# Reordering the casts, low parts and maxima that feed the attention scores, in an eight-core cross-attention and MoE kernel

## The chip, the cores and the metric

The kernel runs on all 8 cores of one Trainium2 chip. Each core computes 256 of the 2048 tokens and needs nothing from the others. The metric is the device time in microseconds (us) of the slowest core. A profiled execution also gives, for each core, a span from its first to its last instruction; all times of a trace below count from the start of that core's span.

## The reference

`x` is (1, 2048, 256) and the context `ctx_768` is (1, 1601, 192); attention has one softmax over all 1601 keys, with the scale of a head of 32. The FFN has two shared and six routed experts and two rounds.

```python
def xattn(x, y):                       # x: layernormed tokens, y: context
    q = x @ Wq + bq
    k = y @ Wk + bk
    v = y @ Wv + bv
    attn = softmax((q @ k.T) / sqrt(32), axis=-1)
    return (attn @ v) @ Wo + bo

x = x + tanh(g_xattn) * xattn(layernorm(x), ctx_768)
x = x + tanh(g_ffn) * ffn(layernorm(x))
```

## The kernel before, in words

Each core holds its 256 tokens as two tiles of 128 (t = 0, 1). The score of a token against all keys is computed without building the keys: the query is multiplied by the key weights first, which gives `zt` (192 context columns and bias rows, by 256 tokens), and `zt` is multiplied by the context, which lies transposed in `yk` with the columns 0 to 127 in one part (A against Y) and 128 to 191 in another (B against YB).

Matrix products of scores, values and FFN run in a rounded type, and accuracy is kept by splitting an operand in a rounded high part and a low part that is raw minus high. For the context this takes, for each of four key blocks b of 400 to 402 keys:

- a cast of the raw part Y (128 partitions x 400): GpSimd at line 434 for blocks 0 and 1, ScalarE at line 497 for blocks 2 and 3;
- a cast of the raw part YB into two places (64 x 800): GpSimd at line 436 for blocks 0 and 1, ScalarE at line 499 for 2 and 3;
- two subtractions on VectorE, `context_low_a` (line 683, 128 x 400) and `context_low_b` (line 688, 64 x 400). I call them low a0 to a3 and low b0 to b3. Both read their two inputs from SBUF.

The query part goes the same way: `keys_high` on ScalarE (line 521) casts the three parts A, B and E (extra rows) of `zt` out of PSUM, and `keys_low` on VectorE (line 696) makes the low part of A, called A_LO, and of E.

TensorE then makes eight score blocks (t, b), each of five passes (line 1079): 40 matmuls. `SCORE_ORDER` sets the order of the blocks and `PASSES` that of the passes; block 0 is done for both tiles together. VectorE takes the maximum of each block (`bank_max`, line 710), joins the four of a tile (line 715), scales and negates (line 718), and ScalarE's exponent of that tile can start (line 533). TensorE then transposes the probabilities (line 1100) and multiplies them by the natural rows of the context (`yn`, lines 1113 and 1117), whose high part ScalarE casts (`rows_high`, line 503) and whose low part GpSimd subtracts (line 446) after all of low b0 to b3. Behind that come the output projection, a layernorm and the FFN, which the change does not touch.

The order of the work on each engine is the order in which the instructions are written; there is no scheduler. Semaphores tie the engines: `y_hi[b]` counts the casts of block b (1 after Y, 2 after YB), `z_act` the casts of `zt`, `y_lo` and `yb_lo` the low parts, `s_mm` the finished score blocks. Transfers are all issued by SyncE (SP) in one sequence: tokens, two parts of the attention weights, context blocks 0 to 3 (`ld_y`, `ld_yb`), the natural rows in two transfers (line 376), the other attention weights and then the FFN's. Ahead of all, TensorE multiplies a constant tile some times (`keep_warm(WARM_START)`, line 999).

The order of VectorE's instructions around the scores is written out in these lines:

```python
context_low_a(0)
keys_low(A, slice(0, P), A_LO)
context_low_b(0)
keys_low(E, slice(0, ONE_LO + 1), E)
for b in (1, 2, 3):
    context_low_a(b)
    context_low_b(b)
```

and after them `bank_max(t, 0)` to `bank_max(t, 3)` and `neg_max(t)` for t = 0, then t = 1.

Of the kernel before, what the change touches and what calls it, by code (L numbers as in the profile page):

```python
# [33 lines left out]
KB = (KEYS + P - 1) // P  # L34
YN_HALF = (range(0, 7), range(7, KB))
SW = KEYS // 4
# [16 lines left out]
Y, YB, Y_LO, YE = 0, 1, 2, 3  # L53
PASSES = ((A, Y), (A_LO, Y), (A, Y_LO), (E, YE), (B, YB))
ONE_LO, ONE_HI = 64, 96
HI, LO = 0, 1
SUM_COL = DC
# [81 lines left out]
def build(nc, x, ctxT, ctxB, ctx, w_att, b_q, b_o, w_ffn, cols, rows, w_router, b_down, norm_rows, out):  # L139
    with ExitStack() as stack:  # L140
# [11 lines left out]
        def sem(name):  # L152
            return stack.enter_context(nc.semaphore(name))
# [133 lines left out]
        ld_yb = [sem(f"ld_yb{b}") for b in range(len(SB))]  # L287
        ld_yn = [sem(f"ld_yn{h}") for h in range(2)]
        ld_w = [[sem(f"ld_w{s}_{m}") for m in range(WMATS[s])] for s in range(WSETS)]
# [39 lines left out]

        def yn_half(v, h):  # L330
            return v[:, YN_HALF[h][0]:YN_HALF[h][-1] + 1, :]

# [24 lines left out]
        def _(sp):  # L357
# [16 lines left out]
            context_block(3)  # L374
            for h in range(2):
                sp.dma_start(yn_half(yn_raw[:, :, LO, :], h), yn_half(ctx, h)).then_inc(ld_yn[h], 16)
            attention_weights(2)
# [28 lines left out]
        def _(pool):  # L406
# [36 lines left out]
            pool.wait_ge(yb_lo, len(SB))  # L443
            for h in range(2):
                pool.wait_ge(yn_split_hi, h + 1)
                nc.gpsimd.tensor_tensor(yn_half(yn[:, :, LO, :], h), yn_half(yn_raw[:, :, LO, :], h), f(yn_half(yn[:, :, HI, :], h)),
                                        ALU.subtract).then_inc(yn_split_lo, 1)
# [45 lines left out]
        def _(act):  # L493
            def context_high(b):
                lo, hi = SB[b]
                act.wait_ge(ld_y[b], 16)
                nc.scalar.copy(yk[:, Y, lo:hi], raw_block(b)[:, 0]).then_inc(y_hi[b], 1)
                act.wait_ge(ld_yb[b], 16)
                nc.scalar.copy(yk[0:DR, YB::2, lo:hi], raw_block(b)[0:DR, 1:2].broadcast_to([DR, 2, hi - lo])).then_inc(y_hi[b], 1)

            def rows_high(h):
                act.wait_ge(ld_yn[h], 16)
                nc.scalar.copy(yn_half(yn[:, :, HI, :], h), yn_half(yn_raw[:, :, LO, :], h)).then_inc(yn_split_hi, 1)

# [14 lines left out]
            def keys_high(part):  # L519
                act.wait_ge(z_mm, part + 1)  # L520
# [32 lines left out]

            rows_high(1)
            exponent(0)
# [103 lines left out]
        def _(dve):  # L659
# [25 lines left out]
            def context_low_b(b):  # L685
                lo, hi = SB[b]
                dve.wait_ge(y_hi[b], 2)
                nc.vector.tensor_tensor(yk[DR:P, YB, lo:hi], raw_block(b)[0:DR, 1], f(yk[0:DR, YB, lo:hi]),  # L688
                                        ALU.subtract).then_inc(yb_lo, 1)
# [4 lines left out]
            def keys_low(part, rows_, column):  # L694
                dve.wait_ge(z_act, part + 1)
# [279 lines left out]
        def _(pe):  # L975
# [64 lines left out]
            for c in range(C):  # L1040
                pe.wait_ge(q_act if c == 0 else q_dve, 1)
                for part in (A, B, E):
# [17 lines left out]
            def scores(t, b, which):  # L1060
                lo, hi = SB[b]
                for n in which:
                    left, right = PASSES[n]
                    if t == 0:
                        if b == 0 and n == 0:
                            pe.wait_ge(z_act, 1)
                        if b == 0 and left in (A_LO, E):
                            pe.wait_ge(z_dve, {A_LO: 1, E: 2}[left])
                        if b == 0 and left == B:
                            pe.wait_ge(z_act, 2)  # L1070
                        if n == 0:
                            pe.wait_ge(y_hi[b], 1)
                        if right == Y_LO:
                            pe.wait_ge(y_lo, b + 1)
                        if right == YB:
                            pe.wait_ge(yb_lo, b + 1)
                        if right == YE:
                            pe.wait_ge(y_hi[b], 2)
                    m = nc.tensor.matmul(ps[:, SCORE[t][b], 0:hi - lo], zt[:, left, t * P:t * P + P], yk[:, right, lo:hi],
# [23 lines left out]
            def value_product(t, i):  # L1103
# [3 lines left out]
                if t == 0:  # L1107
                    for h in range(2):
                        if TGRP[i][-1] in YN_HALF[h]:
                            pe.wait_ge(yn_split_lo, h + 1)  # L1110
# [230 lines left out]
```

## Time and profile before

| what | value |
|---|---|
| median of 3 runs | 119.21 us (119.08 to 119.27) |
| the profiled execution: its time | 119.29 us |
| the profiled execution: span of the slowest core (core 1) | 117.5 us |
| spans of the 8 cores | 115.9 to 117.5 us |
| busy on core 1: TensorE | 109.6 us (93%) |
| VectorE | 83.2 us (71%) |
| ScalarE | 69.9 us (59%) |
| GpSimd | 47.8 us (41%) |

The profiled execution's own time is 0.08 us above the median, and 1.8 us above the span of its slowest core. A busy share is an average over the whole span; a stretch is read from the chain of waits (what each step waited for last, in order of time) and from the timelines of the engines in that stretch. In a timeline a row has the start, the duration, the engine, the source line, the operation, and in brackets the idle time of that engine just before it with what ended it. The queue rows of SP (SPq) are the issuing of transfers, not the transfers.

### The profile page before, as it was taken

To read this page: it belongs to the slowest core of one execution; us is meant where nothing else is said; L and a number is where in the kernel's file an instruction comes from. 1 tells how busy PE (TensorE), PEld (TensorE's weight loads), DVE (VectorE), ACT (ScalarE), POOL (GpSimd) and SP (SyncE) were. 2 spreads that over 40 slices of the span, in tenths; PEclk is the share of its full clock that TensorE was granted. 3 is DMA by queue.
4 is the path that set the end of the run, shared out by engine and by line. 5 is a ranking of instruction groups with operands and counts; after the bars stand their busy time and mean duration, and the time that the engine had idled before them with its cause. 6 is when DMAs were issued, how large, how long until landed. Compare 5 with 4: busy or idle time off the path is not lost.

```text
span 117.5 us, 2321 instructions; the slowest of 8 cores (115.9 to 117.5 us)
## 1 busy us (share of the span) xinstructions
PE 109.6 (93%) x812; PEld 103.2 (88%) x812; DVE 83.2 (71%) x216; ACT 69.9 (59%) x156; POOL 47.8 (41%) x61
## 2 busy tenths in 40 slices
PE   5899999699999999999999999999999999999940
PEld 5556899599997999999999999979999999999930
DVE  0333499964678718969976878762896988588892
ACT  3202593996599768987857647322575754544530
POOL 7438307984079899999224126120000000000220
PEclk9999999999999999999999999999999999999999
DMA  2999996999999200000000000000000000000002
GB/s 70 212 234 253 301 278 151 271 256 282 316 338 378 70 8 0 0 0 6 0 0 0 0 6 0 0 3 0 6 0 0 0 0 6 0 3 0 0 0 89
DMA packets 7401, 10.38 MB, mean 88 GB/s; under 512 B 1095, under 2 KB 3806, under 8 KB 7390
## 3 DMA queue, kind: packets, MB, share of 16 engines
q1 hardware_dynamic: 7242, 10.23, 29.9%
q8 instruction: 6, 0.10, 0.3%
q14 instruction: 5, 0.04, 0.2%
q10 hardware_dynamic: 148, 0.02, 0.1%
HBM read 9.98 MB, written 0.26 MB: 87 GB/s over the span
## 4 chain that ended last, share of the span: by engine, by line
PE 73%; DVE 12%; ACT 5%; DMA 4%; issue 3%; POOLq 1%; SPq 0%; POOL 0%; ACTq 0%; DVEq 0%
PE ps L979 50%; PE ps L1113 4%; DMA wa<-w_att 4%; PE ps L999 4%; PE ps L1100 3%; PE ps L1117 2%; DVE yk L688 2%; PE ps L1022 2%; DVE bmax L710 2%; PE ps L1044 2%; PE ps L1014 2%; PE ps L1056 1%; DVE yk L683 1%; ACT prob L533 1%; ACT sg L601 1%
## 5 line engine op out<-in xcount | busy, mean ns | idle before, releaser
L466 POOL TENSOR_TENSOR w_lo<-w_raw,w_hi 128x512 fp32r<-128x512 f32 x22 | 27.8, 1293 | 17.3 <-ACT w_hi L507 17.3
L824 DVE SCALAR_TENSOR_TENSOR h_lo<-ps,colp,h_hi 128x256 fp32r<-128x256 f32 x32 | 14.0, 478 | 9.0 <-ACT h_hi L593 8.9
L601 ACT ACTIVATE sg<-ps,colp 128x256 f32<-128x256 f32 x32 | 13.4, 472 | 7.2 <-PE ps L979 7.1
L593 ACT ACTIVATE h_hi<-ps,colp 128x256 fp32r<-128x256 f32 x32 | 13.5, 473 | 7.1 <-PE ps L979 6.7
L979 PE MATMUL ps<-h_hi,w_hi 128*128 128x256 f32 x64 | 16.9, 287 | 0.1
L979 PE MATMUL ps<-xT_hi,w_hi 128*128 128x256 f32 x64 | 17.0, 288 | 0.0
L979 PE MATMUL ps<-xT_hi,w_lo 128*128 128x256 f32 x64 | 16.7, 283 | 0.0
L979 PE MATMUL ps<-h_hi,w_lo 128*128 128x256 f32 x64 | 16.5, 280 | 0.0
L486 POOL TENSOR_TENSOR a_lo<-aa,a_hi 128x256 fp32r<-128x256 f32 x2 | 1.5, 744 | 33.5 <-ACT a_hi L612 33.4
L979 PE MATMUL ps<-w_hi,a_hi 128*128 128x256 f32 x56 | 14.5, 280 | 0.0
L979 PE MATMUL ps<-w_lo,a_hi 128*128 128x256 f32 x56 | 14.4, 280 | 0.0
L836 DVE SCALAR_TENSOR_TENSOR ps<-ps,colp,sg 128x256 f32<-128x256 f32 x24 | 10.6, 487 | 4.5 <-ACT sg L601 4.4
L979 PE MATMUL ps<-xT_lo,w_hi 128*128 128x256 f32 x64 | 12.9, 283 | 0.0
L507 ACT CAST w_hi<-w_raw 128x512 fp32r<-128x512 f32 x22 | 12.8, 623 | 0.0
L979 PE MATMUL ps<-h_lo,w_hi 128*128 128x256 f32 x64 | 12.7, 279 | 0.0
L979 PEld LDWEIGHTS ps<-h_hi,w_hi 128*128 128x128 f32 x64 | 12.1, 188 | 0.5 <-DVE a_lo L848 0.3
L979 PEld LDWEIGHTS ps<-xT_hi,w_lo 128*128 128x128 f32 x64 | 12.2, 190 | 0.0
L979 PEld LDWEIGHTS ps<-xT_hi,w_hi 128*128 128x128 f32 x64 | 12.2, 190 | 0.0
L979 PEld LDWEIGHTS ps<-h_hi,w_lo 128*128 128x128 f32 x64 | 12.1, 189 | 0.0
L618 ACT CAST a_hi<-ps 128x512 fp32r<-128x512 f32 x12 | 7.0, 587 | 7.3 <-DVE ps L836 7.3
L979 PE MATMUL ps<-w_hi,a_lo 128*128 128x256 f32 x56 | 11.2, 280 | 0.0
L979 PEld LDWEIGHTS ps<-w_lo,a_hi 128*128 128x128 f32 x56 | 10.6, 188 | 0.0
(157 smaller groups left out, 241.2 us busy)
## 6 DMA issues: line engine op xcount, KB each, us to landing
w_raw<-w_ffn SPq DMA_DIRECT2D x22, 256.0 KB, 8.5
wa<-w_att SPq DMA_DIRECT2D x3, 256.0 KB, 9.1
yn_raw<-ctx SPq DMA_DIRECT2D x1, 672.0 KB, 8.5
y_raw<-ctxT SPq DMA_DIRECT2D x3, 200.0 KB, 7.2
yn_raw<-ctx SPq DMA_DIRECT2D x1, 576.0 KB, 9.5
wa<-w_att SPq DMA_DIRECT2D x1, 320.0 KB, 6.7
y_raw<-ctxB SPq DMA_DIRECT2D x3, 100.0 KB, 7.1
x_in<-x SPq DMA_DIRECT2D x1, 256.0 KB, 3.2
```

What stands on the lines that cost most here:

```text
L466: nc.gpsimd.tensor_tensor(w_lo[s][:, mat(m)], w_raw[s][:, mat(m)], f(w_hi[s][:, mat(m)]), ALU.subtract).then_inc(w_split_lo[s], 1)
L507: nc.scalar.copy(w_hi[s][:, mat(m)], w_raw[s][:, mat(m)]).then_inc(w_split_hi[s], 1)
L593: nc.scalar.activation(h_hi[:, n % 2, c, :], ps[:, H_BANKS[n % 3], c * TOK:c * TOK + TOK], ACT.Identity, bias=colp[:, BU + C * k + c:BU + ...
L601: nc.scalar.activation(sg[:, n % 2, c, :], ps[:, G_BANKS[n % 2], c * TOK:c * TOK + TOK], ACT.Silu, bias=colp[:, BG + C * k + c:BG + C * k ...
L618: nc.scalar.copy(a_hi[:, m % 3], activations(r, k)).then_inc(a_act, C)
L688: nc.vector.tensor_tensor(yk[DR:P, YB, lo:hi], raw_block(b)[0:DR, 1], f(yk[0:DR, YB, lo:hi]), ALU.subtract).then_inc(yb_lo, 1)
L824: nc.vector.scalar_tensor_tensor(out=h_lo[:, n % 2, c, :], in0=ps[:, H_BANKS[n % 3], c * TOK:c * TOK + TOK], scalar=colp[:, BU + C * k + c ...
L836: nc.vector.scalar_tensor_tensor(out=dst, in0=ps[:, H_BANKS[n % 3], c * TOK:c * TOK + TOK], scalar=colp[:, BU + C * k + c:BU + C * k + c + 1],
L979: last = nc.tensor.matmul(dst, left, right, start=(start and i == 0), stop=(stop and i == len(pairs) - 1))
L999: nc.tensor.matmul(ps[:, bank, 0:WARM], warm_rows[:, 0:P], warm_rows[:], start=True, stop=True)
L1100: m = nc.tensor.transpose(ps[:, SCORE[t][i], n * P:n * P + P], prob[t][:, kb * P:kb * P + P], ident[:])
L1113: nc.tensor.matmul(ps[:, U_BANK[t], 0:2 * DC], pT_hi[t][:, kb * P:kb * P + P], yn[:, kb, :, :].rearrange("p h d -> p (h d)"), start=(kb == ...
```

## The change

Five things are written in another order or in other pieces:

1. VectorE does low b0 and low a1 right after low a0, ahead of A_LO; low b3 comes after the first maximum.
2. The cast of YB for block 0 goes from GpSimd to ScalarE, between ScalarE's copy of the query and its casts of `zt`; GpSimd casts Y of blocks 0 and 1 and then YB of block 1. The YB casts get a semaphore of their own for each block, `yb_hi[b]`.
3. The parts of `zt` are made and cast in the order A, E, B. The passes of a score block put (A, Y_LO) ahead of (A_LO, Y).
4. `SCORE_ORDER` does blocks 1, 2 and 3 of tile 0 before those of tile 1.
5. The natural rows come in three transfers, casts and subtractions (6, 3 and 4 of the 13 row groups) in place of two (7 and 6), and `WARM_START` is 12 in place of 11.

```diff
-YN_HALF = (range(0, 7), range(7, KB))
+YN_PART = (range(0, 6), range(6, 9), range(9, KB))
...
-PASSES = ((A, Y), (A_LO, Y), (A, Y_LO), (E, YE), (B, YB))
+PASSES = ((A, Y), (A, Y_LO), (A_LO, Y), (E, YE), (B, YB))
+Z_ORDER = (A, E, B)
...
-SCORE_ORDER = [(0, 0), (1, 0), (0, 1), (1, 1), (0, 2), (0, 3), (1, 2), (1, 3)]
+SCORE_ORDER = [(0, 0), (1, 0), (0, 1), (0, 2), (0, 3), (1, 1), (1, 2), (1, 3)]
...
-WARM_START, WARM_GAP, WARM_NORM = 11, 3, 16
+WARM_START, WARM_GAP, WARM_NORM = 12, 3, 16
...
+        yb_hi = [sem(f"yb_hi{b}") for b in range(len(SB))]
...
             for b in (0, 1):
                 lo, hi = SB[b]
                 pool.wait_ge(ld_y[b], 16)
                 nc.gpsimd.tensor_copy(yk[:, Y, lo:hi], raw_block(b)[:, 0]).then_inc(y_hi[b], 1)
-                pool.wait_ge(ld_yb[b], 16)
-                nc.gpsimd.tensor_copy(yk[0:DR, YB::2, lo:hi], raw_block(b)[0:DR, 1:2].broadcast_to([DR, 2, hi - lo])).then_inc(y_hi[b], 1)
+            lo, hi = SB[1]
+            pool.wait_ge(ld_yb[1], 16)
+            nc.gpsimd.tensor_copy(yk[0:DR, YB::2, lo:hi], raw_block(1)[0:DR, 1:2].broadcast_to([DR, 2, hi - lo])).then_inc(yb_hi[1], 1)
...
-            keys_high(A)
-            keys_high(B)
-            keys_high(E)
-            context_high(2)
-            context_high(3)
+            context_high_b(0)
+            for part in Z_ORDER:
+                keys_high(part)
+            for b in (2, 3):
+                context_high_a(b)
+                context_high_b(b)
             rows_high(0)
+            rows_high(1)
...
-            rows_high(1)
+            rows_high(2)
             exponent(0)
...
             context_low_a(0)
+            context_low_b(0)
+            context_low_a(1)
             keys_low(A, slice(0, P), A_LO)
-            context_low_b(0)
             keys_low(E, slice(0, ONE_LO + 1), E)
-            for b in (1, 2, 3):
-                context_low_a(b)
-                context_low_b(b)
+            context_low_b(1)
+            context_low_a(2)
+            context_low_b(2)
+            context_low_a(3)
...
-            for t in range(TILES):
-                for b in range(len(SB)):
-                    bank_max(t, b)
-                neg_max(t)
+            bank_max(0, 0)
+            context_low_b(3)
+            for b in range(1, len(SB)):
+                bank_max(0, b)
+            neg_max(0)
+            for b in range(len(SB)):
+                bank_max(1, b)
+            neg_max(1)
```

What this does to the order on VectorE, from low a0 to the scaled maximum of tile 0. The 128x400 rows of `yk` are low a, the 64x400 rows low b, the `zt` rows A_LO (128 partitions) and E (65). Before:

```order
L683 TENSOR_TENSOR yk<-y_raw,yk 128x400
L696 TENSOR_TENSOR zt<-ps,zt 128x256
L688 TENSOR_TENSOR yk<-y_raw,yk 64x400
L696 TENSOR_TENSOR zt<-ps,zt 65x256
L683 TENSOR_TENSOR yk<-y_raw,yk 128x400
L688 TENSOR_TENSOR yk<-y_raw,yk 64x400
L683 TENSOR_TENSOR yk<-y_raw,yk 128x400
L688 TENSOR_TENSOR yk<-y_raw,yk 64x400
L683 TENSOR_TENSOR yk<-y_raw,yk 128x402
L688 TENSOR_TENSOR yk<-y_raw,yk 64x402
L710 TENSOR_REDUCE bmax<-ps 128x1 x4
L718 TENSOR_SCALAR negm<-rmax,score_scale 128x1
```

And with the change:

```order
L691 TENSOR_TENSOR yk<-y_raw,yk 128x400
L696 TENSOR_TENSOR yk<-y_raw,yk 64x400
L691 TENSOR_TENSOR yk<-y_raw,yk 128x400
L704 TENSOR_TENSOR zt<-ps,zt 128x256
L704 TENSOR_TENSOR zt<-ps,zt 65x256
L696 TENSOR_TENSOR yk<-y_raw,yk 64x400
L691 TENSOR_TENSOR yk<-y_raw,yk 128x400
L696 TENSOR_TENSOR yk<-y_raw,yk 64x400
L691 TENSOR_TENSOR yk<-y_raw,yk 128x402
L720 TENSOR_REDUCE bmax<-ps 128x1
L696 TENSOR_TENSOR yk<-y_raw,yk 64x402
L720 TENSOR_REDUCE bmax<-ps 128x1 x3
```

Two lows (b0 and a1) now stand ahead of the A_LO row and seven instructions instead of nine lie between it and the last three maxima; the number of instructions is the same.

On GpSimd, the casts of the context (128x400 is Y, 64x2x400 is YB) and the first work behind them. Before:

```order
L434 CAST yk<-y_raw 128x400
L436 CAST yk<-y_raw 64x2x400
L434 CAST yk<-y_raw 128x400
L436 CAST yk<-y_raw 64x2x400
L439 AFFINE_SELECT tri<-tri 128x36
```

And with the change, where one YB cast is gone and the Y cast of block 1 comes directly after that of block 0:

```order
L436 CAST yk<-y_raw 128x400 x2
L439 CAST yk<-y_raw 64x2x400
L442 AFFINE_SELECT tri<-tri 128x36
L445 MEMSET wp 128x2 x2
L449 TENSOR_TENSOR yn<-yn_raw,yn 128x6x192
```

On ScalarE, from the copy of the query on; the added row is the cast of YB of block 0, ahead of the three casts of `zt`:

```order
L523 COPY q_102<-ps 128x256
L505 CAST yk<-y_raw 64x2x400
L527 CAST zt<-ps 128x256 x3
L500 CAST yk<-y_raw 128x400
L505 CAST yk<-y_raw 64x2x400
```

Before, the three casts of `zt` came directly after that copy.

## Rows read from the trace of the kernel before

**Rows 1.** Spans and granted clocks of cores: the slowest and two others.

```profile
core 1: 117.5 us, clock 0.998
core 2: 116.3 us, clock 0.993
core 4: 117.0 us, clock 0.997
```

**Rows 2.** Chain that ended last on core 1, 13 to 23 us: start, us, what.

```profile
13.71 0.57 DVE yk L688
...
17.67 0.57 DVE yk L688
...
18.28 2.03 DVE bmax L710 x4
...
20.77 1.45 ACT prob L533 x2
...
22.36 1.61 PE ps L1100 x13
```

**Rows 3.** By line and by tile, core 1: ns (min/median/max), first and last start.

```profile
L1079 PE MATMUL ps<-yk,zt x40: 337/345/529, 13.3 to 20.9; 128*128 128x400 f32 x30, 128*128 128x402 f32 x10
...
L499 ACT CAST yk<-y_raw x2: 860/862/863, 14.4 to 15.6; 64x800 fp32r<-64x800 f32 x1, 64x804 fp32r<-64x804 f32 x1
```

**Rows 4.** Timeline of core 1: VectorE, then GpSimd, then ScalarE.

```profile
11.11 0.56 DVE L683 TENSOR_TENSOR yk<-y_raw,yk 128x400 fp32r<-128x400 f32 x1
13.26 0.42 DVE L696 TENSOR_TENSOR zt<-ps,zt 128x256 fp32r<-128x256 f32 x1 [1.58 <-ACT zt L521]
...
10.69 0.52 POOL L434 CAST yk<-y_raw 128x400 fp32r<-128x400 f32 x1
11.15 1.23 POOL L436 CAST yk<-y_raw 64x800 fp32r<-64x800 f32 x1
...
12.85 1.24 ACT L521 CAST zt<-ps 128x256 fp32r<-128x256 f32 x3 [2.15 <-PE ps L1044]
```

**Rows 5.** Timeline of core 4: VectorE, then GpSimd.

```profile
10.85 1.66 DVE L683 TENSOR_TENSOR yk<-y_raw,yk 128x400 fp32r<-128x400 f32 x1 [0.16 <-POOL yk L434]
12.75 0.42 DVE L696 TENSOR_TENSOR zt<-ps,zt 128x256 fp32r<-128x256 f32 x1 [0.24 <-ACT zt L521]
...
10.77 0.85 POOL L436 CAST yk<-y_raw 64x800 fp32r<-64x800 f32 x1
11.56 0.51 POOL L434 CAST yk<-y_raw 128x400 fp32r<-128x400 f32 x1
12.03 1.19 POOL L436 CAST yk<-y_raw 64x800 fp32r<-64x800 f32 x1
```

**Rows 6.** Timeline of core 2: VectorE, then GpSimd.

```profile
9.98 1.19 DVE L683 TENSOR_TENSOR yk<-y_raw,yk 128x400 fp32r<-128x400 f32 x1 [0.15 <-POOL yk L434]
11.90 0.42 DVE L696 TENSOR_TENSOR zt<-ps,zt 128x256 fp32r<-128x256 f32 x1 [0.73 <-ACT zt L521]
...
9.90 0.85 POOL L436 CAST yk<-y_raw 64x800 fp32r<-64x800 f32 x1
10.96 0.59 POOL L434 CAST yk<-y_raw 128x400 fp32r<-128x400 f32 x1 [0.22 <-DMA y_raw<-ctxT]
11.77 0.85 POOL L436 CAST yk<-y_raw 64x800 fp32r<-64x800 f32 x1 [0.22 <-DMA y_raw<-ctxB]
```

**Rows 7.** Timeline of core 1: natural rows, issued by SP, cast by ScalarE, subtracted by GpSimd.

```profile
7.16 1.42 SPq L376 DMA_DIRECT2D yn_raw<-ctx x2
16.37 2.37 ACT L503 CAST yn<-yn_raw 128x1344 fp32r<-128x1344 f32 x2
18.33 5.68 POOL L446 TENSOR_TENSOR yn<-yn_raw,yn 128x1344 fp32r<-128x1344 f32 x2 [5.64 <-DVE yk L688]
```

**Rows 8.** Timeline of TensorE on core 1: transposes of the tokens, value products of the third group.

```profile
4.12 1.09 PE L1008 MATMUL ps<-ident,x_in 128*128 128x128 f32 x4 [0.22 <-DMA x_in<-x]
25.51 0.70 PE L1113 MATMUL ps<-yn,pT_hi 128*128 128x384 f32 x3
```

More of the change, by code:

```diff
@@ L287, in build @@
         ld_yb = [sem(f"ld_yb{b}") for b in range(len(SB))]
-        ld_yn = [sem(f"ld_yn{h}") for h in range(2)]
+        ld_yn = [sem(f"ld_yn{h}") for h in range(len(YN_PART))]
         ld_w = [[sem(f"ld_w{s}_{m}") for m in range(WMATS[s])] for s in range(WSETS)]
@@ L328, in raw_block, with yn_part @@
             return y_raw[:, 2 * lo:2 * hi].rearrange("p (h n) -> p h n", h=2)
-        def yn_half(v, h):
-            return v[:, YN_HALF[h][0]:YN_HALF[h][-1] + 1, :]
+        def yn_part(v, h):
+            return v[:, YN_PART[h][0]:YN_PART[h][-1] + 1, :]
         def attended(t):
@@ L374, in _ @@
             context_block(3)
-            for h in range(2):
-                sp.dma_start(yn_half(yn_raw[:, :, LO, :], h), yn_half(ctx, h)).then_inc(ld_yn[h], 16)
+            for h in range(len(YN_PART)):
+                sp.dma_start(yn_part(yn_raw[:, :, LO, :], h), yn_part(ctx, h)).then_inc(ld_yn[h], 16)
             attention_weights(2)
@@ L443, in _ @@
             pool.wait_ge(yb_lo, len(SB))
-            for h in range(2):
+            for h in range(len(YN_PART)):
                 pool.wait_ge(yn_split_hi, h + 1)
-                nc.gpsimd.tensor_tensor(yn_half(yn[:, :, LO, :], h), yn_half(yn_raw[:, :, LO, :], h), f(yn_half(yn[:, :, HI, :], h)),
+                nc.gpsimd.tensor_tensor(yn_part(yn[:, :, LO, :], h), yn_part(yn_raw[:, :, LO, :], h), f(yn_part(yn[:, :, HI, :], h)),
                                         ALU.subtract).then_inc(yn_split_lo, 1)
@@ L493, in _, with context_high_a @@
         def _(act):
-            def context_high(b):
+            def context_high_a(b):
                 lo, hi = SB[b]
@@ L497, in context_high, with context_high_b @@
                 nc.scalar.copy(yk[:, Y, lo:hi], raw_block(b)[:, 0]).then_inc(y_hi[b], 1)
+            def context_high_b(b):
+                lo, hi = SB[b]
                 act.wait_ge(ld_yb[b], 16)
-                nc.scalar.copy(yk[0:DR, YB::2, lo:hi], raw_block(b)[0:DR, 1:2].broadcast_to([DR, 2, hi - lo])).then_inc(y_hi[b], 1)
+                nc.scalar.copy(yk[0:DR, YB::2, lo:hi], raw_block(b)[0:DR, 1:2].broadcast_to([DR, 2, hi - lo])).then_inc(yb_hi[b], 1)
             def rows_high(h):
                 act.wait_ge(ld_yn[h], 16)
-                nc.scalar.copy(yn_half(yn[:, :, HI, :], h), yn_half(yn_raw[:, :, LO, :], h)).then_inc(yn_split_hi, 1)
+                nc.scalar.copy(yn_part(yn[:, :, HI, :], h), yn_part(yn_raw[:, :, LO, :], h)).then_inc(yn_split_hi, 1)
             def set_high(s, m):
@@ L519, in keys_high @@
             def keys_high(part):
-                act.wait_ge(z_mm, part + 1)
+                act.wait_ge(z_mm, Z_ORDER.index(part) + 1)
                 nc.scalar.copy(zt[:, part, :], ps[:, Z_BANKS[part], 0:TOK]).then_inc(z_act, 1)
-            keys_high(A)
-            keys_high(B)
-            keys_high(E)
-            context_high(2)
-            context_high(3)
+            context_high_b(0)
[4 more added lines that the diff above has]
+                context_high_b(b)
             rows_high(0)
+            rows_high(1)
             def exponent(t):
@@ L686, in context_low_b @@
                 lo, hi = SB[b]
-                dve.wait_ge(y_hi[b], 2)
+                dve.wait_ge(yb_hi[b], 1)
                 nc.vector.tensor_tensor(yk[DR:P, YB, lo:hi], raw_block(b)[0:DR, 1], f(yk[0:DR, YB, lo:hi]),
@@ L694, in keys_low @@
             def keys_low(part, rows_, column):
-                dve.wait_ge(z_act, part + 1)
+                dve.wait_ge(z_act, Z_ORDER.index(part) + 1)
                 nc.vector.tensor_tensor(zt[rows_, column, :], ps[rows_, Z_BANKS[part], 0:TOK], f(zt[rows_, part, :]),
@@ L1041, in _ @@
                 pe.wait_ge(q_act if c == 0 else q_dve, 1)
-                for part in (A, B, E):
+                for part in Z_ORDER:
                     start = WK + c * KW + {A: 0, B: P, E: P + DR}[part]
@@ L1069, in scores @@
                         if b == 0 and left == B:
-                            pe.wait_ge(z_act, 2)
+                            pe.wait_ge(z_act, Z_ORDER.index(B) + 1)
                         if n == 0:
@@ L1077, in scores @@
                         if right == YE:
-                            pe.wait_ge(y_hi[b], 2)
+                            pe.wait_ge(yb_hi[b], 1)
                     m = nc.tensor.matmul(ps[:, SCORE[t][b], 0:hi - lo], zt[:, left, t * P:t * P + P], yk[:, right, lo:hi],
@@ L1107, in value_product @@
                 if t == 0:
-                    for h in range(2):
-                        if TGRP[i][-1] in YN_HALF[h]:
+                    for h in range(len(YN_PART)):
+                        if TGRP[i][-1] in YN_PART[h]:
                             pe.wait_ge(yn_split_lo, h + 1)
```

## The prediction, made before the changed kernel was run

> **What bounds the kernel now.** I read the chain of waits of the slowest core first. From the low part of A on (13.26 us) it runs on VectorE without a break: seven lows of the context with that of E between them, four maxima, the joining and scaling, then the exponent at 20.77 [rows 2, 4]. The reader is to see that each step there starts within 0.04 us of the end of the one before: the lows are 0.57 us long and 0.61 apart (17.67 to 18.28) [rows 2]. Only at 22.36 does the chain go back to TensorE.
>
> Then I asked whether TensorE could be the real limit. Its 40 score passes start from 13.3 to 20.9, at most 0.195 us apart on the mean, each 0.345 long [rows 3]. Tile 0 needs six blocks in the old order and the maxima come later than the blocks, so in this stretch VectorE's own queue decides.
>
> Third, the idle time. VectorE does nothing for 1.58 us before A_LO, ScalarE nothing for 2.15 us before its casts of `zt` [rows 4]. The change moves two lows into the first gap and a cast into the second.
>
> Fourth, the other cores, since the time is that of the slowest. From the start of A_LO to the end, core 1 takes 117.5 - 13.26 = 104.24, core 4 117.0 - 12.75 = 104.25, core 2 116.3 - 11.90 = 104.40 [rows 1, 4 to 6]. What comes behind A_LO is rigid; cores differ in when A_LO starts. So the question is two-fold: how much shorter is the chain behind A_LO, and does A_LO still start when it did.
>
> **The change part by part.**
>
> *Behind A_LO.* Low b0 and low a1 leave the chain: 2 x 0.60 = 1.20 us. No instruction comes in; low b3 only changes place with the first maximum. One wait could show: low b2 needs ScalarE's YB cast of block 2, which on core 1 starts at 14.4 and lasts 0.86 [rows 3], so ends at 15.27. Of the 5.02 us from A_LO to the first maximum (13.26 to 18.28), A_LO takes 0.45 (to 13.71) and the seven lows 4.23, which leaves 0.34 for E [rows 2, 4]. So VectorE gets to low b2 at 13.26 + 0.45 + 0.34 + 2 x 0.60 = 15.25, a delay of 0.02 to 0.05. I take -1.17.
>
> *Is tile 0 ready for its maxima?* It now needs 25 passes; the last starts by 13.3 + 24 x 0.195 = 18.0 and ends by 18.3. By the new queue the maximum of block (0, 3) starts at 19.8 (18.28 + 3 x 0.51, from the row of four in 2.03) - 1.17 = 18.6 [rows 2, 3]. Low b3 ends near 17.65, before its pass. All 40 passes are out by 21.1 and the transposes would start at 22.36 - 1.17 = 21.2. So TensorE's work covers nothing away and hides nothing up to this gain, but not much more would be had: about 0.1 us.
>
> *Ahead of A_LO.* This is where I expect the change to give something back. VectorE's lows and GpSimd's casts can hold each other up. On core 4 low a0 takes 1.66 us, on core 2 1.19, on core 1 0.56 [rows 4 to 6]. On core 2 it starts 0.08 after a GpSimd cast that lasts until 10.75 and ends 0.42 after that. On core 4 it outlasts two casts, to 12.07, and ends 0.44 later. The other way round, the YB cast on core 1, issued 0.04 after low a0 began, takes 1.23 in place of the 0.85 of an undisturbed one [rows 4, 5]. Before, one low ran beside these casts. Now three do, and A_LO waits behind them on VectorE, with all that follows.
>
> Core 1: low a0 11.11 to 11.67 as before; the YB cast of block 1 waits for it as before and ends at 12.38 [rows 4]; low b0, ready at 11.7, gets through 0.42 later, at 12.80; low a1 12.83 to 13.40; A_LO at 13.43 in place of 13.26: +0.17.
>
> Core 4: the Y cast of block 0 ends near 10.82, so low a0 runs 10.85 to 11.41, now undisturbed, as GpSimd's YB cast of block 0 is gone. Block 1 has landed by 11.56 [rows 5]; its Y cast is done between 11.8 and 12.05. If low b0 comes next (12.2 to 12.5), the YB cast ends at 13.05 to 13.3 and low a1 0.42 later: A_LO at 13.5 to 13.75. If the YB cast comes next, low b0 ends at 13.2 and low a1 at 13.8. I take 13.65 in place of 12.75: +0.90.
>
> So core 1 would end at 117.5 - 1.17 + 0.17 = 116.50 and core 4, now the slowest, at 117.0 - 1.17 + 0.90 = 116.73. Span 117.5 to 116.73: **-0.77 us**. The bounds: no conflict at all, -1.17; low b0 and a1 both behind both casts on core 4, A_LO at 13.9, -0.52; a core with still later context than these, up to no gain.
>
> The Trainium skill, page "SBUF — State Buffer", section "Who interferes with whom", says that a VectorE instruction with two SBUF inputs and a GpSimd instruction that reads SBUF exclude each other, and that the second is blocked until the first has finished. The rows above differ: the one held up ends 0.42 us after the other in place of a whole 0.56. By the page's rule A_LO on core 4 would start near 14.0 and the gain would be 0.45 us, 118.76 on the median; I go by the rows.
>
> *ScalarE's added cast* (0.86, rows 3) fits in its 2.15 us gap, and the casts behind it are the same [rows 4]. If YB of block 0 landed over 1.2 us after ScalarE asks for it, the casts of `zt` would be late; on core 4 it had landed by 10.77 [rows 5], so the cast would end by 11.65, against A_LO's old start at 12.75. Cost: nothing.
>
> *Natural rows.* Same bytes, one more issue on SP: some 0.7 us (1.42 for two), ahead of the other attention weights, `rowp` and the FFN weights on that queue [rows 7]. The value products are not held: the subtractions, 5.68 us in all and starting 0.5 to 1 us sooner than 18.33, finish part 0 after 2.6 us and part 1 after 3.9, at about 22; the third group's product was at 25.51 [rows 7, 8]. The casts end near 18.8, before the exponent at 19.6. If that cover were gone it would cost what it is late, one for one; I count nothing.
>
> *One warm-up matmul*: TensorE sat idle 0.22 us for the tokens on core 1 [rows 8], and the matmul fits there; on a core whose tokens come sooner it can cost up to about 0.2, before the gap ahead of A_LO. Bounds 0 and +0.2; I take 0.
>
> *The order A, E, B and the passes*: E's cast comes earlier than its use by more than before, B's use is at the end of block 0. Nothing on the chain.
>
> **Sum.** 119.29 - 0.77 = 118.52 for the profiled execution, which stands 0.08 over the median; on the median 119.21 - 0.77, **118.45 us**.
>
> **The rivals.**
>
> 1. *The lows fit in the gap everywhere.* Low a0 to A_LO leaves 13.26 - 11.11 = 2.15 us on core 1 for three lows of 0.60 [rows 4]. For: GpSimd has a cast less there, and the context may land sooner. Against: rows 5 and 6, where even one low was held up for 0.6 to 1.1 us. Time: 119.21 - 1.17 = 118.04.
>
> 2. *The hold-up eats nearly all.* For: on core 2 the casts of block 1 wait for their transfers (10.96 and 11.77) [rows 6]; a1 would come behind the YB cast, at 12.65 + 0.42 = 13.1, and A_LO at 13.15 in place of 11.90, +1.25 on that core. On a core that is also late from the start, this leaves 0 to 0.4. Against: core 2 is an early one (116.3). Time: 118.85 to 119.2, say 119.05.
>
> 3. *Slower.* The same mechanism past its break-even: low a1 ends later than 13.26 + 1.17 = 14.43 on some core. That needs block 1's YB cast to end after 14.0, thus its transfer at 13.1; the latest YB of block 1 here was in by 12.03 [rows 5]. If such a core comes up 0.2 to 0.5 later, 119.4 to 119.7. It decides on where the transfers of that run stand, not on the code.
>
> 4. *The change does not do what it says*: low b2 or a3 waits for ScalarE instead, so that the chain moves over to ScalarE's casts. ScalarE's last context cast starts at 15.6 and ends at 16.5 [rows 3], low b3 needs it at 17.0 (15.25 + 2 x 0.60 + one maximum): slack of 0.5. I give it no chance of its own.
>
> **How the numbers follow.** Forecast (gain 0.45 to 1.0) 0.56; rival 1 (gain over 1.0) 0.27; rival 2 0.13; rival 3 0.04. A measurement of this kernel can tell about 0.2%, 0.24 us, from no change. All of the forecast and rival 1, and about half of rival 2, is a gain over that: faster 0.89. Same: the other half of rival 2, 0.07. Slower 0.04. The range takes in rival 1 with 0.1 us of what TensorE would still allow, 117.95, and goes up into rival 2 to 118.90; outside lie about 0.05 below and 0.12 above.
>
> **What would show it.** In the changed profile: low b0 and a1 ahead of A_LO, five instructions on VectorE between A_LO and the first maximum in place of eight; from A_LO's start to the exponent 6.34 us in place of 20.77 - 13.26 = 7.51 on core 1 [rows 2, 4]; from A_LO's start to the end about 103.1 on every core. Right if VectorE's lows beside GpSimd's casts last over 0.6 us on the slowest core and the idle time before its A_LO is gone. Wrong towards rival 1 if VectorE still sits idle before A_LO on all cores; wrong altogether if A_LO to exponent is not shorter by about 1.2 us, or if TensorE waits for `yn` or for weights later on.

## The result and the profile after

The changed kernel takes 117.94 us in the median of 4 runs (117.76 to 117.99), the kernel before 119.24 beside it (119.08 to 120.02). The ratio is 0.9875, with an interval of 0.9831 to 0.9919: faster by 1.30 us. Forecast were 118.45 and a range from 117.95 to 118.90, so the direction was right, the gain was larger than the forecast's 0.77, and the time fell 0.01 under the range. (Five single runs of 128.7 to 130.7 us, of several kernels, in which cores of one die show a granted clock near 0.82, are left out below.)

The spans of two cores, in the profiled execution of the changed kernel:

```profile
core 1: 115.1 us, clock 0.996
core 2: 116.2 us, clock 1.000
```

The slowest core is now core 2 with 116.2; before it was core 1 with 117.5 [rows 1]. The chain of waits of core 2, from A_LO to the exponent (start, duration, engine, tile, line):

```profile
13.28 0.66 DVE zt L704 x2
13.98 0.57 DVE yk L696
...
16.36 0.48 DVE bmax L720
16.88 0.57 DVE yk L696
17.48 1.55 DVE bmax L720 x3
19.49 1.45 ACT prob L541 x2
```

Between A_LO and the first maximum there are now four lows of the context where rows 2 and 4 had seven; low b3 (16.88) stands between the first maximum and the other three, and these run back to back (three in 1.55), so TensorE is ready when they are. From the start of A_LO (13.20 in the timeline) to the exponent it is 6.29 us, against 7.51 on core 1 before. On the eight cores it is 6.29 to 6.35, forecast 6.34; A_LO to the end of the span is 103.0 to 103.2, forecast 103.1. Behind A_LO the prediction held to a few hundredths in this execution.

Ahead of A_LO, the timeline of core 2 (ScalarE's cast of YB, GpSimd's cast, three lows, the casts of `zt`, A_LO with E's low):

```profile
10.39 0.86 ACT L505 CAST yk<-y_raw 64x800 fp32r<-64x800 f32 x1
...
10.80 0.85 POOL L439 CAST yk<-y_raw 64x800 fp32r<-64x800 f32 x1 [0.18 <-DMA y_raw<-ctxB]
10.89 1.18 DVE L691 TENSOR_TENSOR yk<-y_raw,yk 128x400 fp32r<-128x400 f32 x1
...
12.11 0.57 DVE L696 TENSOR_TENSOR yk<-y_raw,yk 64x400 fp32r<-64x400 f32 x1
...
12.64 1.24 ACT L527 CAST zt<-ps 128x256 fp32r<-128x256 f32 x3 [1.39 <-PE ps L1058]
12.71 0.58 DVE L691 TENSOR_TENSOR yk<-y_raw,yk 128x400 fp32r<-128x400 f32 x1
13.20 0.74 DVE L704 TENSOR_TENSOR zt<-ps,zt 128x256 fp32r<-128x256 f32 x2
```

The hold-up is there: low a0 begins 0.09 behind a GpSimd cast and takes 1.18, ending 0.42 after the cast, the same 0.42 as in rows 6. But it hardly costs anything on this core. In the profiled execution of before A_LO started 0.40 to 0.41 behind the start of the casts of `zt` [rows 4]; here it is 13.20 - 12.64 = 0.56, so it is 0.16 late, where the forecast had +0.90 for the slowest core. Below, "late" is always this distance less 0.40. On the eight cores A_LO is 0.06 to 0.39 late.

Why is core 2 the slowest? TensorE's matmuls at the start, core 2 first and then core 1 (the x4 at L1028 are those of the sums, behind them the first four projections):

```profile
5.45 1.87 PE L1028 MATMUL ps<-wa,minus 128*2 128x256 f32 x4 [0.19 <-DMA wa<-w_att]
7.24 1.13 PE L1036 MATMUL ps<-xn_t,wa 128*128 128x256 f32 x4
...
5.19 1.02 PE L1028 MATMUL ps<-wa,minus 128*2 128x256 f32 x4
6.14 1.13 PE L1036 MATMUL ps<-xn_t,wa 128*128 128x256 f32 x4
```

On core 2 the four take 1.87 us, on core 1 1.02: they run at about half the rate. I call such a core slow-starting. A_LO starts 1.20 later on core 2 than on core 1: 0.26 of this is the start of these four matmuls, 0.84 their duration and 0.10 the hold-up of the lows. In the profiled execution of before four of eight cores had 1.86 to 1.87 there; in that of the changed kernel only core 2 has. The same matmuls before, on core 1, the slowest, and on core 2:

```profile
5.42 1.87 PE L1014 MATMUL ps<-wa,minus 128*2 128x256 f32 x4 [0.21 <-DMA wa<-w_att]
...
5.04 1.12 PE L1014 MATMUL ps<-wa,minus 128*2 128x256 f32 x4
```

### The profile page after: what moved, and what is told of

Same layout as the page of the kernel before. It is cut to its first block, busy times and chain, and to the rows that moved or that the text cites. A ratio compares the mean times of both kernels' runs of the same rounds, so it can differ in the third digit from the quotient of the medians.

```text
span 116.2 us, 2326 instructions; the slowest of 8 cores (114.8 to 116.2 us)
## 1 busy us (share of the span) xinstructions
PE 109.4 (94%) x813; PEld 103.3 (89%) x813; DVE 83.8 (72%) x216; ACT 70.8 (61%) x158; POOL 47.3 (41%) x61
## 4 chain that ended last, share of the span: by engine, by line
PE 72%; DVE 13%; ACT 4%; DMA 4%; issue 3%; POOLq 1%; SPq 0%; POOL 0%; ACTq 0%; DVEq 0%
PE ps L993 51%; PE ps L1127 4%; DMA wa<-w_att 4%; PE ps L1013 4%; PE ps L1114 3%; DVE yk L691 2%; PE ps L1131 2%; DVE yk L696 2%; DVE bmax L720 2%; PE ps L1036 2%; PE ps L1028 2%; PE ps L1070 1%; ACT prob L541 1%; ACT sg L609 1%; PE ps L1270 1%
```

## The experiments

Two questions stood open: why the hold-up cost so little, and where the rest of the gain comes from. The theories: **H**, the hold-up of the lows decides when A_LO starts on the slowest core; **F** (rival 1), it does not, the lows fit in the gap there; **L**, the two lows are all of the gain; **W**, the twelfth warm-up matmul has a share, as TensorE comes to its full rate sooner. Each kernel is the changed kernel with one edit, if not said otherwise. Times are medians in us (lowest to highest, runs). Where an expectation speaks of a late-clock core, that is a slow-starting one. The kernels ran in four sets, in the order in which they stand here (four, four, the next two headings, the last two), each with runs of the kernel before on the same chip. The changed kernel itself ran again only in the first set. The times of the kernel before fall into two groups (last section); the medians of the lower one are 119.0 to 119.25 in the four sets, so a comparison of kernels from different sets is good to about 0.2.

**The changed kernel again.**

> The changed kernel itself, timed beside the experiments of this group. All theories: 117.9 us, 1.3 below the kernel before.

117.81 (117.71 to 117.96, 6); kernel before beside it 119.55 (118.78 to 121.02, 17). The slowest core is core 6, slow-starting with 1.87, and there A_LO is not late at all:

```profile
11.90 0.58 DVE L691 TENSOR_TENSOR yk<-y_raw,yk 128x400 fp32r<-128x400 f32 x1
12.45 1.24 ACT L527 CAST zt<-ps 128x256 fp32r<-128x256 f32 x3 [1.39 <-PE ps L1058]
12.85 0.85 DVE L704 TENSOR_TENSOR zt<-ps,zt 128x256 fp32r<-128x256 f32 x2 [0.37 <-ACT zt L527]
```

VectorE has done all three lows and sits idle for 0.37. The cores on which A_LO is 0.53 and 0.56 late (4 and 7) have `zt` a full 1.0 sooner. So in this execution F holds.

**More work for GpSimd: the YB cast of block 0 back on GpSimd.**

```diff
 for b in (0, 1):  # GpSimd
     ... cast Y of block b
+    ... cast YB of block b
-... cast YB of block 1
...
-context_high_b(0)  # ScalarE
```

> The changed kernel with the cast of YB of block 0 back on GpSimd, between the Y casts of blocks 0 and 1, so that four casts stand beside the three lows. Hold-up: A_LO on the slowest core 0.4 to 1.0 us behind its cast of zt, 118.3 to 118.9. Fit: 117.9.

117.93 (117.83 to 118.27, 5). GpSimd and VectorE of core 7, with ScalarE's casts of `zt`:

```profile
10.03 0.85 POOL L438 CAST yk<-y_raw 64x800 fp32r<-64x800 f32 x1
10.11 1.65 DVE L689 TENSOR_TENSOR yk<-y_raw,yk 128x400 fp32r<-128x400 f32 x1 [0.59 <-POOL yk L436]
...
11.18 1.24 ACT L526 CAST zt<-ps 128x256 fp32r<-128x256 f32 x3 [2.15 <-PE ps L1056]
11.29 1.19 POOL L438 CAST yk<-y_raw 64x800 fp32r<-64x800 f32 x1
11.80 1.10 DVE L694 TENSOR_TENSOR yk<-y_raw,yk 64x400 fp32r<-64x400 f32 x1
...
13.43 0.74 DVE L702 TENSOR_TENSOR zt<-ps,zt 128x256 fp32r<-128x256 f32 x2
```

A_LO is 1.85 late here (13.43 - 11.18 - 0.40), far more than the forecast's 0.90, and in this execution, the longest of the five with 118.27, core 7 is the slowest by 0.2. But it is a core with an early `zt` (sums in 1.02). On three of the four slow-starting cores A_LO is 0.00 to 0.08 late, and they end at 115.8 to 115.9; on the fourth it is 0.60. So the hold-up falls mostly on cores that have time to lose, and the median hardly moves; but where it takes more than that time, as on core 7 with its 116.5, it costs some 0.6. H's 118.3 to 118.9 is missed all the same.

**Less work for GpSimd: the YB cast of block 1 on ScalarE too, the mask `tri` later.**

```diff
-... cast YB of block 1, affine_select of tri  # GpSimd, tri now at the end
...
 context_high_b(0)  # ScalarE
+context_high_b(1)
```

> The changed kernel with the cast of YB of block 1 moved from GpSimd to ScalarE (between the cast of YB of block 0 and those of zt) and GpSimd's affine_select of tri moved behind its work on the natural rows, so that only two 0.52 us casts on GpSimd stand beside the three lows. Hold-up: A_LO starts within 0.05 us of ScalarE's cast of zt on every core (0.05 to 0.38 before), 117.6 to 117.8. Fit: 117.9, no change.

117.93 (117.87 to 118.21, 6). No low is held up now; core 2, the slowest:

```profile
11.96 0.57 DVE L689 TENSOR_TENSOR yk<-y_raw,yk 128x400 fp32r<-128x400 f32 x1
12.51 1.24 ACT L524 CAST zt<-ps 128x256 fp32r<-128x256 f32 x3 [0.63 <-PE ps L1056]
12.91 0.85 DVE L702 TENSOR_TENSOR zt<-ps,zt 128x256 fp32r<-128x256 f32 x2 [0.38 <-ACT zt L524]
```

A_LO is at most 0.11 late on any core, and nothing is gained, as F expected. But from the exponent to the end this kernel takes 96.9 to 97.0 on every core in place of the control's 96.6 to 96.8 (see the last section), so the hold-up that is left in the changed kernel can cost its median up to about 0.2, and this run alone doesn't tell that from nothing.

**Eleven warm-up matmuls.**

```diff
-WARM_START, WARM_GAP, WARM_NORM = 12, 3, 16
+WARM_START, WARM_GAP, WARM_NORM = 11, 3, 16
```

> The changed kernel with 11 warm-up matmuls, as before, in place of 12. Theory warm-up (the twelfth matmul brings TensorE's faster clock sooner on most cores, and part of the gain is its): 118.2 to 118.5, and three or more cores on which the four matmuls of the weight sums take 1.8 us. Theories hold-up (VectorE's lows and GpSimd's casts block each other ahead of A_LO, which gives back part of 1.2 us) and fit (the lows fit in idle time and nothing is given back): 117.9 within 0.15, as the slowest core waits for something else than the tokens.

118.16 (117.58 to 120.58, 12): 0.35 over the control; nine of the twelve runs lie above all of the control's, three inside or below its range. Five of eight cores have sums of 1.86 or 1.87. On the slowest, core 5, both causes meet: sums of 1.87, and A_LO 0.42 late. This speaks for W.

**The kernel before with twelve.**

```diff
-WARM_START, WARM_GAP, WARM_NORM = 11, 3, 16
+WARM_START, WARM_GAP, WARM_NORM = 12, 3, 16
```

> The kernel before with one thing of the change, twelve warm-up matmuls in place of eleven. Theory W (the twelfth matmul takes away the late-clock cores, and with them a part of the median of before): the times of before spread less, no single core's span over 117.7 us, median 118.9 to 119.2, 0.1 to 0.6 us under the kernel before. Theory L (all of the gain is the two lows that leave the chain behind A_LO): 119.1 to 119.5, the same as the kernel before, with the same single long cores. If the twelfth matmul itself holds the first transposes: slower by up to 0.2 us.

118.82 (118.31 to 119.00, 11). The kernel before, run in turn with it, gave 118.60 to 121.01 in 28 runs, 16 of them at 119.87 or more; the ratio of the two, with the seven longest of these left out, is 0.9949 (0.9912 to 0.9985). This alone is 0.42 under the 119.24 of the result. Against the twelve runs of before that stayed under 119.5 here (median 119.0) it is 0.2, against the median of all 28 (119.98) 1.2: what the matmul is worth hangs on how often the long runs come. W holds, L falls.

**The two lows back behind A_LO.**

```diff
 context_low_a(0)
+keys_low(A, slice(0, P), A_LO)
 context_low_b(0)
-context_low_a(1)
-keys_low(A, slice(0, P), A_LO)
 keys_low(E, slice(0, ONE_LO + 1), E)
+context_low_a(1)
```

> The changed kernel, with the lows of b0 and a1 put back behind A_LO and all else of the change kept. Theory L (two lows of 0.60 us each leave the chain from A_LO to the exponent, and nothing of note is given back ahead of A_LO): 118.9 to 119.1 us, 1.1 to 1.2 over the changed kernel's 117.8 to 117.9, and 7.4 to 7.6 us from A_LO to the exponent on every core. The forecast's own sum (0.40 us of this given back ahead of A_LO by the hold-up of VectorE's lows beside GpSimd's casts): only 0.7 to 0.8 over the changed kernel, 118.6 to 118.7, with A_LO right behind its cast here.

118.83 (118.58 to 118.97, 12). On core 5, the slowest:

```profile
12.65 0.42 DVE L704 TENSOR_TENSOR zt<-ps,zt 128x256 fp32r<-128x256 f32 x1 [1.58 <-ACT zt L527]
```

The idle 1.58 of rows 4 is back, A_LO to the exponent is 7.51 to 7.54 on every core, and A_LO is late nowhere. Against the 117.81 of the control and the 117.95 of the kernel with the natural rows in two parts (below, from the same set), the two lows are worth 0.88 to 1.02. That lies between the two expectations: of the 1.17 behind A_LO some 0.15 to 0.3 is given back, neither nothing nor 0.40. And this kernel, which has every part of the change but the lows, equals the kernel before with twelve (118.82) to 0.01: casts, passes, order of A, E, B, natural rows and score order are together worth nothing that these runs can tell.

**The score blocks in the old order.**

```diff
-SCORE_ORDER = [(0, 0), (1, 0), (0, 1), (0, 2), (0, 3), (1, 1), (1, 2), (1, 3)]
+SCORE_ORDER = [(0, 0), (1, 0), (0, 1), (1, 1), (0, 2), (0, 3), (1, 2), (1, 3)]
```

> The changed kernel with the score blocks in the order of before, tile 1's block 1 fourth instead of sixth. If tile 0's last block then comes one TensorE block (five passes) later and the maximum of it waits: 118.4 to 118.7 us, 0.5 to 0.8 over the changed kernel, with the idle time ahead of the last maxima of tile 0 put down to PE. If the lows on VectorE are what ends last there and TensorE has time to spare: 117.8 to 118.0, no change.

118.62 (118.19 to 119.68, 12): +0.7 to +0.8. VectorE and the exponent on core 4, the slowest of the profiled execution:

```profile
12.09 1.19 DVE L691 TENSOR_TENSOR yk<-y_raw,yk 128x400 fp32r<-128x400 f32 x1 [0.41 <-POOL yk L436]
...
13.21 0.74 DVE L704 TENSOR_TENSOR zt<-ps,zt 128x256 fp32r<-128x256 f32 x2
...
17.48 1.27 DVE L720 TENSOR_REDUCE bmax<-ps 128x1 f32<-128x400 f32 x2
19.13 0.57 DVE L720 TENSOR_REDUCE bmax<-ps 128x1 f32<-128x401 f32 x1 [0.37 <-PE ps L1093]
```

The last maximum waits 0.37 for TensorE and the two ahead of it take 1.27, where 0.51 apart they would take 1.08; A_LO to the exponent is 6.94 to 6.99 on all cores. So the order of the score blocks earns nothing of its own, but without it most of the gain of the lows would have gone into this wait. Core 4 also shows the forecast's own case: slow-starting (sums 1.87) with a context cast so late that low a1 is held up for 1.19, and A_LO 0.55 late. It happens, but on one only of the three slow-starting cores of this execution; on the other two A_LO is 0.10 and 0.11 late.

**The natural rows in two parts.**

```diff
-YN_PART = (range(0, 6), range(6, 9), range(9, KB))
+YN_PART = (range(0, 7), range(7, KB))
...
 rows_high(0)  # ScalarE
-rows_high(1)
...
-rows_high(2)
+rows_high(1)
```

> The changed kernel with the natural rows in two transfers and casts, as in the kernel before, the second cast behind the first and ahead of the exponent. The forecast's price for the three parts is 0: 117.8 to 118.0 us, the second cast ends by 18.4 on most cores and the exponent waits for the negative maximum. Rival: the second part lands at 17.5 to 18 us on some cores and its longer cast ends after the negative maximum, the exponent comes up to 0.3 us late there: 118.0 to 118.2.

117.95 (117.76 to 119.72, 6). On two cores, 2 and 4, the exponent starts right behind the second cast with no idle time; these are not the slowest. The price of nothing holds. But the slowest, core 1 with 116.1, shows the hold-up, with sums of only 1.40; its casts of `zt`, low a1 and A_LO:

```profile
11.65 1.24 ACT L527 CAST zt<-ps 128x256 fp32r<-128x256 f32 x3 [0.45 <-PE ps L1057]
...
12.02 1.11 DVE L690 TENSOR_TENSOR yk<-y_raw,yk 128x400 fp32r<-128x400 f32 x1
13.05 0.74 DVE L703 TENSOR_TENSOR zt<-ps,zt 128x256 fp32r<-128x256 f32 x2
```

A_LO is 1.00 late. The two slow-starting cores of this execution end at 115.9 and 116.0, so that this costs it 0.1 to 0.2.

**The context 256 KB later.**

```diff
+attention_weights(2)  # SP
 context_block(0)
...
-attention_weights(2)
 attention_weights(3)
```

> The changed kernel with the third part of the attention weights (256 KB) transferred ahead of the context in place of behind the natural rows, so that context and natural rows land some 0.9 us later. Theory H (the hold-up of the lows hangs on when the context lands, and was small on the slowest core only because GpSimd's casts were over before TensorE's clock let A_LO come): A_LO stands 0.5 to 1.1 us behind its cast on late-clock cores too, in place of 0 to 0.16, and the time is 118.2 to 118.9 us. Theory F (the lows fit in the gap whatever lands when): A_LO at most 0.2 us behind its cast on the slowest core, 117.8 to 118.0. Beside either, the natural rows land later, and the exponent may wait for their third cast: the idle time ahead of it then names its transfer and not the negative maximum.

118.95 (118.16 to 120.6, 10), 1.1 over the control, or 0.96 without the three runs of 120.28 to 120.6. Core 6, the slowest of the profiled execution:

```profile
11.40 0.86 ACT L505 CAST yk<-y_raw 64x800 fp32r<-64x800 f32 x1 [1.85 <-DMA y_raw<-ctxB]
12.16 0.90 ACT L527 CAST zt<-ps 128x256 fp32r<-128x256 f32 x3
12.29 0.80 DVE L696 TENSOR_TENSOR yk<-y_raw,yk 64x400 fp32r<-64x400 f32 x1
12.62 1.19 POOL L439 CAST yk<-y_raw 64x800 fp32r<-64x800 f32 x1
...
13.12 1.11 DVE L691 TENSOR_TENSOR yk<-y_raw,yk 128x400 fp32r<-128x400 f32 x1
...
14.16 0.74 DVE L704 TENSOR_TENSOR zt<-ps,zt 128x256 fp32r<-128x256 f32 x2
...
20.45 1.36 ACT L541 ACTIVATE prob<-ps,negm,score_scale 128x1200 f32<-128x1200 f32 x1 [1.56 <-DVE negm L728]
```

Here the hold-up decides: GpSimd's first cast starts at 11.03 (at 9.74 to 11.03 over the cores, in place of 8.16 to 9.27 in the changed kernel), low a1 runs beside the last one, and A_LO is 1.60 late on a core whose sums took only 1.28. ScalarE's added cast has a part in it too: it waits 1.85 for its transfer and ends at 12.26, and only then can the casts of `zt` start. F, as it was put, falls. H is right in the time but not in the place: on the cores with sums of 1.70 to 1.87 A_LO is only 0.28 to 0.38 late, and a core with a short start became the slowest. The exponent waits for the negative maximum on all cores, so the natural rows are not the cause. What makes the three long runs is not shown.

**Eight, thirteen and fourteen warm-up matmuls.**

```diff
-WARM_START, WARM_GAP, WARM_NORM = 12, 3, 16
+WARM_START, WARM_GAP, WARM_NORM = 8, 3, 16
```

> The changed kernel with eight warm-up matmuls in place of twelve. Theory W (what TensorE does before the transposes decides when its granted clock rises, and the core on which it rises last sets the time): the four sums matmuls take 1.6 to 1.9 us on at least six cores in place of one, on some cores the matmuls behind them run at the lower clock too, and single cores come out 1 to 2.5 us longer: 118.3 to 120.5 us, with a wide spread. Rival (the number of warm-up matmuls does nothing, the long cores come from elsewhere): 117.7 to 118.0 with the narrow spread of the changed kernel.

119.04 (118.73 to 120.15, 10), +1.2. All eight cores have sums of 1.86 or 1.87. TensorE on core 4, the slowest:

```profile
4.25 1.09 PE L1022 MATMUL ps<-ident,x_in 128*128 128x128 f32 x4 [0.98 <-DMA x_in<-x]
5.26 1.86 PE L1028 MATMUL ps<-wa,minus 128*2 128x256 f32 x4
7.06 2.08 PE L1036 MATMUL ps<-xn_t,wa 128*128 128x256 f32 x4
```

Now the first projections are slow as well, 2.08 in place of 1.13. The window view of the same execution, core 4 and then core 5 (busy time with the number of instructions for PE, PEld, DVE, ACT and POOL; then the granted clock, the DMA share and GB/s):

```profile
7.20:8.50 1.30, 1.30 (x3) 1.03 (x4) 0.38 (x1) 0.00 (x0) 0.00 (x0) 1.00 0.95 260
...
7.20:8.50 1.30, 1.30 (x8) 1.04 (x9) 0.28 (x1) 0.10 (x1) 0.00 (x0) 1.00 0.98 268
```

In the same 1.3 us core 4 gets through 3 matmuls and core 5 through 8 (two of these with 128 columns, all others with 256). The column of the granted clock reads 1.00 on both, so it doesn't show the difference. The durations do: the four sums matmuls take 7.06 - 5.26 = 1.80 from start to start here and 6.14 - 5.19 = 0.95 on core 1 of the changed kernel, a factor of 1.9, close to that between the two levels of 1.2 and 2.4 GHz. The Trainium skill, page "TensorE: Matmul & The Clock Gate", section "What's actually happening", says that the throttled state is the default and that activity releases it. These rows agree with that: with fewer matmuls ahead of the tokens TensorE stays slow for longer.

> The changed kernel with thirteen warm-up matmuls. Theory W: the late-clock cores get rarer still (sums matmuls 1.02 to 1.5 us on all cores), the transposes can't start before 4.1 us in place of 3.9, which only cores with an early x feel: 117.4 to 117.8 us. Rival: the slowest core loses as much by the thirteenth matmul (0.2 us) as the clock gives: 117.8 to 118.0.

117.77 (117.58 to 117.88, 3). One core of eight is slow-starting, the transposes start at 4.12 to 4.33.

> The changed kernel with fourteen warm-up matmuls. Theory W: no core with a late clock is left, the transposes can't start before 4.3 us, behind x on nearly all cores, and every core loses 0.1 to 0.4 us there: 117.5 to 117.9 us, with the cores closer together. If the clock no longer matters: 118.0 to 118.2.

117.80 (117.48 to 117.88, 4). Two cores of eight are still slow-starting, the transposes start at 4.21 or later. Neither differs measurably from the changed kernel. That the later start takes back what the rate gives would fit, but is not shown.

Over all profiled executions, cores whose sums take 1.80 or more: with eight 8 of 8, with eleven 17 of 40, with twelve 16 of 72, with thirteen and fourteen 3 of 24.

**The kernel before, three more executions.** Unchanged, to find one of its long runs.

> The kernel before, unchanged, for its spans and a profile. If the profiled run is one of the long ones (119.9 us or over): theory W expects on the long core that not only the four sums matmuls but also the four first projections behind them (1.13 us in the profiled execution of before) run at the lower clock, 1.8 to 2.2 us, the query's copies begin at 11.0 to 11.5 us in place of 10.3, and A_LO starts at 13.9 to 14.5. Rival: the clock's stretches are as on the other cores, and x_in, the weights or the context land 1 to 2 us late. If it is one of the others: 118.6 to 119.4 and at most four sums matmuls at 1.87 us, as before.

> The same kernel before, a second look, with the same expectations.

> The same kernel before, a third look, with the same expectations.

119.25, 119.76 and 119.02. The second has the longest core found in a profile, core 3 with 118.0:

```profile
4.57 1.09 PE L1008 MATMUL ps<-ident,x_in 128*128 128x128 f32 x4 [0.66 <-DMA x_in<-x]
5.58 1.87 PE L1014 MATMUL ps<-wa,minus 128*2 128x256 f32 x4
7.38 1.72 PE L1022 MATMUL ps<-xn_t,wa 128*128 128x256 f32 x4
```

Both theories have a part in it. The tokens come 0.45 later than on core 1 [rows 8], of which 0.16 is left at the start of the sums (5.58 against 5.42). Behind the longer idle time the first projections take 1.72, between the 1.13 of a fast core and the 2.08 of the kernel with eight, against 1.37 on core 1. Together that is the 0.51 by which A_LO starts later here (13.77), and so does the end. No run of 119.87 or over is among the three, so what makes those 1 us longer still is not shown; that none came in the eleven runs with twelve matmuls, against 16 of 28 beside them with eleven, is.

**Fourteen, and the YB cast of block 1 on ScalarE.** The edit of the kernel with less work for GpSimd, with the mask in its old place, and `WARM_START` 14.

> The changed kernel with fourteen warm-up matmuls and the YB cast of block 1 on ScalarE too, ahead of the casts of zt, so that GpSimd casts only the two Y blocks; the mask stays where it is. Theory: with fourteen, the slowest cores are no longer the late-clock ones alone but also early ones on which A_LO stands 0.3 to 1.1 us behind its cast; without GpSimd's long cast A_LO is at most 0.1 late there, and the time is 117.4 to 117.7 us. Rival: the slowest core is a late-clock core in nearly all runs, or ScalarE's second cast holds the casts of zt: 117.8 to 118.0. Behind the exponent 96.7 to 96.8 us if it was the mask's place that cost 0.15 us in the kernel with that cast and the mask moved; 96.9 to 97.0 if it was the cast.

118.00 (117.96 to 118.22, 6). A_LO is at most 0.08 late, and the slowest cores are two with sums of 1.79 and 1.60: the rival. Nothing beats the changed kernel.

## Why the prediction was wrong, step by step

- *Behind A_LO, -1.17*: right. 7.51 became 6.29 to 6.41 on every core of the two profiles of the changed kernel (6.29 to 6.30 where A_LO is 0.15 late or more, 6.41 on core 6 of the control, where it is not late), and putting the lows back restores 7.51. That TensorE hides nothing of this was right too, and hung on the new score order: with the old one it takes back 0.7 to 0.8.
- *Ahead of A_LO, +0.40 given back*: the step that failed in size, and in it "I take 13.65 in place of 12.75: +0.90" for core 4. The mechanism exists (lows of 1.1 to 1.2 us that end 0.42 after a cast, casts of 1.19 that end 0.7 after a low), and in other executions it does what was forecast (0.55 late on a slow-starting core with the old score order, 0.60 with GpSimd's fourth cast, 1.00 and 1.60 on the slowest core with the rows in two parts and with a late context). But A_LO was 0.16 and 0.00 late on the slowest core of the two profiles of the changed kernel, and 0.15 to 0.3 was given back by the medians. The sign that the forecast named for being right came true on core 2 (a low of 1.18, no idle time before A_LO), but it says nothing of the size. The forecast took one execution, in which a late context and a slow start fell on the same core, for the rule. Over the eight profiles that share the changed kernel's context casts and transfers (the changed kernel, the control, eight, eleven, thirteen and fourteen matmuls, the old score order, the rows in two parts), A_LO is late by 0.29 at most on 21 of the 23 slow-starting cores (sums of 1.80 or more), by 0.42 and 0.55 on the other two. Of the 41 other cores eleven have it 0.5 to 1.15 late, with sums of 1.02 to 1.40. With each core's lateness taken off its span the slowest would end 0.00 to 0.41 sooner, 0.16 on the mean: an estimate from the spans that agrees with the 0.15 to 0.3 of the medians.
- *One warm-up matmul, "Bounds 0 and +0.2; I take 0"*: the step that failed in sign. It is worth -0.35 (118.16 against 117.81) or -0.42 (118.82 against 119.24; 0.2 to 1.2 beside the runs of before in its own set). The bounds left out a gain with no reason given, although the sums' 1.87 on core 1, against 1.12 on core 2 (the rows in the first section), stood in the timelines. The prediction saw that "cores differ in when A_LO starts" and didn't ask why.
- *ScalarE's cast, natural rows, A, E, B*: 0 was right; 0.01 together is what was measured. The condition under which the forecast said that ScalarE's cast would cost something, YB of block 0 over 1.2 us behind, came with the late context (1.85).
- The sum, by the medians: 0.88 to 1.02 for the lows, 0.35 to 0.42 for the twelfth matmul, 0.01 for the rest, 1.24 to 1.45 against 1.30 measured, with the 0.2 of a comparison across sets in each term. (The forecast's own last step, 119.21 - 0.77, is 118.44.) Rival 1 was near for the lows, but its 118.04 held nothing for the matmul; that the time came out so near to it is partly chance. Rivals 2 and 3 needed a still later context; with one (the context 256 KB later) the gain over the kernel before beside it indeed shrank, to 0.23 by the medians (119.18 and 118.95), near rival 2's 0.16.

## What to carry to other kernels

The time of a many-core kernel is a maximum: a cost that one profile shows on some cores counts only if it falls on those that are late anyway, or is larger than the time that the others have to lose. So ask first what makes the slowest core slow, and whether that and the cost come together. Price even the smallest edit at the start of the program from both sides: one matmul of 0.2 us in otherwise idle time gave over a quarter of this gain. And before work is moved off one engine's chain, count when the next engine delivers, since a gain of 1.2 us was here within one reordering of being halved.

## What the runs showed of the hardware

The kernel before is spread over two groups, 118.6 to 119.6 us and 119.8 to 121.8; the second had 28 of its 63 runs beside the first twelve kernels, and none of the 11 with one more warm-up matmul. In each of the 28 the longest core is at 118.1 to 120.0 us, while the median core is at 116.2 to 117.2: one or two cores make the time, not all.

Moving the YB cast of block 1 to ScalarE makes the stretch from the exponent to the end 0.15 to 0.2 us longer, with the mask early or late. It comes in at one place, the first activation of the FFN. ScalarE, in the control (core 2) and in the kernel with fourteen and that cast moved (core 4):

```profile
40.65 0.84 ACT L601 ACTIVATE h_hi<-ps,colp 128x256 fp32r<-128x256 f32 x2 [0.88 <-PE ps L993]
...
41.30 0.84 ACT L599 ACTIVATE h_hi<-ps,colp 128x256 fp32r<-128x256 f32 x2 [1.19 <-PE ps L991]
```

Against the exponent the first comes 22.08 us later and the second 22.41, though the matmuls that it waits for start at the same distance (20.31 and 20.32). It is so on every core: 22.08 to 22.12 in the changed kernel and the control, 22.40 to 22.43 in the two kernels with the moved cast. Some 0.1 of these 0.3 us is made up behind it. What holds it is not shown.
